# Projecting q in slot 3 of a group's pipeline instead of slot 8, with a ring of eight turned softmaxes

**Trace summary.** One profiled execution on the slowest core, in us unless ns is written; L12 is line 12 of the kernel. 1 busy time (PEld: TensorE's weight loads), 2 busy tenths in 40 slices (PEclk: granted clock), 3 DMA queues, 4 the chain that ended last, 5 costly groups with the idle time before them and its releaser, 6 DMA issues.

```text
span 428.2 us, 10938 instructions; the slowest of 8 cores (425.3 to 428.2 us)
## 1 busy us (share of the span) xinstructions
PE 398.4 (93%) x2729; PEld 262.5 (61%) x2729; DVE 386.0 (90%) x1499; ACT 339.3 (79%) x1074; POOL 359.7 (84%) x572
## 2 busy tenths in 40 slices
PE   5998798799999999999999999999999999989982
PEld 4676576667766666666666666666665655544420
DVE  4369779999999999999999999999989999888877
ACT  3366755578889898888888889888888877977983
POOL 6457634749999899999998999998889888989984
PEclk9999989999999999999999999999999999999998
DMA  5522201000011111111111011000000000010011
GB/s 166 92 65 66 58 15 48 25 2 28 26 49 52 49 51 52 51 50 51 51 51 43 10 51 51 26 26 27 25 28 27 26 26 27 25 52 25 26 50 49
DMA packets 11185, 18.40 MB, mean 43 GB/s; under 512 B 1267, under 2 KB 3059, under 8 KB 11124
## 3 DMA queue, kind: packets, MB, share of 16 engines
q1 hardware_dynamic: 10980, 17.51, 13.4%
q10 hardware_dynamic: 144, 0.20, 0.2%
HBM read 9.31 MB, written 8.39 MB: 41 GB/s over the span
## 4 chain that ended last, share of the span: by engine, by line
PE 68%; DVE 11%; ACT 7%; issue 7%; POOL 6%; DVEq 0%; ACTq 0%; POOLq 0%
PE pq L466 10%; PE px L512 10%; PE px L514 9%; PE px L513 9%; PE t L378 8%; PE t L429 5%; DVE acc L1054 4%; ACT prod L654 3%; PE t L384 3%; POOL xn L753 2%; DVE st L903 1%; PE pk L415 1%; PE px L466 1%; PE pq L401 1%; PE pq L403 1%
## 5 line engine op out<-in xcount | busy, mean ns | idle before, releaser
L654 ACT ACTIVATE prod<-px,gate 128x128 f32<-128x128 f32 x512 | 148.6, 395 | 13.8 <-PE px L514 12.7
L1054 DVE SCALAR_TENSOR_TENSOR acc<-px,gate,acc 128x128 f32<-128x128 f32 x312 | 107.2, 343 | 1.8
L512 PE MATMUL px<-we_h,x2h 128*128 128x512 f16 x256 | 96.9, 379 | 5.4 <-DVE acc L1054 3.0
L514 PE MATMUL px<-we_h,x2l 128*128 128x512 f16 x256 | 97.0, 379 | 0.0
L513 PE MATMUL px<-we_l,x2h 128*128 128x512 f16 x256 | 97.0, 379 | 0.0
L805 POOL TENSOR_TENSOR prod<-prod 128x1280 f32<-128x1280 f32 (+1 forms) x31 | 86.2, 2780 | 4.7 <-ACT prod L654 4.7
L753 POOL TENSOR_SCALAR xn<-xa,nmean,rs 128x128 f32<-128x128 f32 x128 | 55.4, 448 | 20.9 <-ACT rs L608 20.9
L770 POOL TENSOR_SCALAR xn<-x,nmean,rs 128x128 f32<-128x128 f32 x128 | 55.4, 447 | 0.2 <-ACT rs L608 0.2
L466 PE MATMUL pq<-mix,qt 128*128 128x256 f32 x224 | 54.3, 385 | 0.0
L813 POOL TENSOR_TENSOR prod<-prod 128x640 f32<-128x640 f32 (+1 forms) x31 | 46.0, 1483 | 0.1
L1054 DVE SCALAR_TENSOR_TENSOR acc<-px,gate,x 128x128 f32<-128x128 f32 x104 | 36.1, 347 | 10.5 <-PE px L514 9.9
(11 more groups left out here) (169 smaller groups left out, 971.5 us busy)
## 6 DMA issues: line engine op xcount, KB each, us to landing
xa<-in_x SPq DMA_DIRECT2D x32, 256.0 KB, 2.7
out<-acc SPq DMA_DIRECT2D x31, 256.0 KB, 2.0
prod<-in_L_ffn_expert_w SPq DMA_DIRECT2D x1, 512.0 KB
out<-acc SPq DMA_DIRECT2D x2, 128.0 KB, 1.7
wq<-in_L_conv_w_qkv ACTq DMA_DIRECT2D x1, 192.0 KB, 3.6
wo<-in_L_conv_w_out SPq DMA_DIRECT2D x1, 64.0 KB, 4.6
bo<-in_L_conv_b_out SPq DMA_DIRECT2D x1, 64.0 KB, 6.1
ln_s<-in_L_conv_ln_scale SPq DMA_DIRECT2D x1, 64.0 KB, 9.3
```

The lines of the kernel that those rows point to most:

```text
L512: mm(bank, hi, we_h[:, w], start=True, stop=False)
L514: mm(bank, lo, we_h[:, w], start=False, stop=True).then_inc(S["exps" if half else "expv"], 1)
L654: last = af(prod[:, m % 2, e, tile_of(t)], unit_bank(m, 2 * t + 1)[:, e * P:(e + 1) * P], ACT.Copy, scale=gate[:, m % 2, t, HALF + e:HALF ...
L1054: v.scalar_tensor_tensor(out=a, in0=unit_bank(m, 2 * t)[:, e * P:(e + 1) * P], scalar=gate[:, m % 2, t, e:e + 1], in1=x2[:, m % X2, tile_o ...
```

**Starting point.**

| what | value |
|---|---|
| time, median of 3 runs (range) | 429.11 us (428.85 to 430.66) |
| the profiled execution's own time | 429.99 us |
| its span on the slowest core (all cores) | 428.2 us (425.3 to 428.2) |
| busy over the span: PE, DVE, ACT, POOL | 398.4, 386.0, 339.3, 359.7 us |
| 24 to 28 us (k alone): PE, DVE, ACT, POOL | 4.00, 3.21, 2.81, 1.73 of 4 us |
| 44 to 50 us (k and q): the same | 5.20, 5.70, 5.49, 3.22 of 6 us |
| 200 to 280 us (all steps): the same | 80.00, 78.27, 71.13, 77.48 of 80 us |
| 330 to 360 us (q, attention, experts): the same | 28.48, 29.61, 24.13, 25.79 of 30 us |
| 376 to 400 us (attention, experts): the same | 21.41, 20.88, 19.52, 22.18 of 24 us |

**Computes.**

```python
# x: (32, 64, 64, 128) float32
def attention(x, w_qkv, w_out, b_out, ln_scale):      # x is already layer-normalised
    q, k, v = split(x @ w_qkv)                        # 4 heads of 32
    q = softmax(q, axis=head_dim) / sqrt(32)
    k = softmax(k, axis=tokens)                       # over the 4096 tokens of an image
    context = einsum('bnhd,bnhe->bhde', k, v / 4096)
    out = einsum('bhde,bnhd->bnhe', context, q) @ w_out + b_out
    return layernorm(out) * ln_scale

x = x + attention(layernorm(x), ...)
p = softmax(layernorm(x) @ router_w + router_b)       # 8 experts, the 2 likeliest are mixed
x = x + sum(gate_k * (layernorm(x) @ expert_w[k] + expert_b[k]) for k in top2(p))
```

**Modification.** The q steps move five slots earlier, from lags 8 to 10 to lags 3 to 5, and the attention stays at lag 11; the phases r8, r9 and r10 therefore begin at slots 3, 4 and 5, `fill` is gone, and `tail` begins at slot 37. The turned softmax qt waits up to six slots for the attention in a ring of eight instead of two, x1h and x1l need a ring of six instead of ten, and k uses the bank `pk` alone from the start. The orders within the phases are as before.

```diff
-EARLY_O, EARLY_K, EARLY_C, EARLY_P = 4, 10, 7, 7
+EARLY_O, EARLY_K, EARLY_C, EARLY_P = 4, 10, 7, 0
 LAG = dict(
-    st1=0, xn1=1, x1t=1, hi1=1, lo1=1, q=8, kt=2, qmax=8, qsub=8, qexp=9, qsum=9, qr=9, qn=10, qt=10, qtc=10,
+    st1=0, xn1=1, x1t=1, hi1=1, lo1=1, kt=2, q=3, qmax=3, qsub=3, qexp=4, qsum=4, qr=4, qn=5, qt=5, qtc=5,
...
-    "fill": dict(
-        pe=("prepare cv cturn mixp ket kt x1t ctx"),
-        act=("prepare kexp ke nmean rlog cnt cn shrink hi1 rexp"),
-        pool=("xn1 prepare"),
-        dve=("rk st1.0 st1.1 mix prepare bound lo1 csum cm"),
-    ),
...
-PHASES = [(0, 'boot'), (3, 'fill'), (8, 'r8'), (9, 'r9'), (10, 'r10'), (11, 'r11'), (12, 'r12'), (13, 'r13'), (14, 'r14'), (15, 'main'), (34, 'drain'), (42, 'tail')]
+PHASES = [(0, 'boot'), (3, 'r8'), (4, 'r9'), (5, 'r10'), (11, 'r11'), (12, 'r12'), (13, 'r13'), (14, 'r14'), (15, 'main'), (34, 'drain'), (37, 'tail')]
...
-    XA, QE, X2, XN, XH = 16, 4, 8, 4, 10
+    XA, QE, QT, X2, XN, XH = 16, 4, 8, 8, 4, 6
...
-        qn, qt = sb("qn", [P, 2, T * P]), sb("qt", [P, 2, T * P])
+        qn, qt = sb("qn", [P, 2, T * P]), sb("qt", [P, QT, T * P])
...
             def attend(m):
...
-                    last = mm(attention_banks(m)[:, t * 2 * P:(t + 1) * 2 * P], qt[:, m % 2, tile_of(t)], mix[:, b % 2, :], start=True, stop=True)
+                    last = mm(attention_banks(m)[:, t * 2 * P:(t + 1) * 2 * P], qt[:, m % QT, tile_of(t)], mix[:, b % 2, :], start=True, stop=True)
...
             def copy_qt(m):
                 act.wait_ge(S["qt"], m + 1)
-                at_least(act, S["o"], m - 1)
-                nc.scalar.copy(qt[:, m % 2, :], t1[:, :]).then_inc(S["qtc"], 1)
+                at_least(act, S["o"], m - QT + 1)
+                nc.scalar.copy(qt[:, m % QT, :], t1[:, :]).then_inc(S["qtc"], 1)
```

**Effect.** The edit cost 3.0% of the run time.

The changed kernel takes 442.77 us (median of 4 runs, 442.64 to 443.0) against 429.88 us before on the same chip: a ratio of 1.0301, 95% interval 1.0272 to 1.0331, so it is slower by 12.9 us. The profiled execution took 443.0 us and spans 441.2 us on its slowest core.

The account below looks back on a forecast made before the run. Early slots were bound by a round of about 6.2 us through q's single bank, the end by VectorE, then TensorE. 429.1 + 13 - 6.4 gave about 435.5 us, taken as 434.5 for overlap; 427.5 to 441, 8 times in 10.

Parts of the forecast that it names:

- the largest term: Slots 5 to 9: five rounds in slot 10's order, about 6.2 us each, take 31 us, 12 more.
- slot 10: Among slots 8 to 34, where q is present before and after: steady slots should keep their length.
- the end: Slots 35 to 41: VectorE bounds slots 35 to 38, without q TensorE at about 8.4 us; 6.4 us back.
- slots 3 and 4: Early slots ahead of slots 5 to 9: lose about 1 us together.
- an overlap that did not come: Early slots: part of the round overlaps better than the chain says, so 434.5 instead of about 435.5 us.
- a round through the single bank of q: Slots 5 to 9: the next q waits for the subtraction, last on VectorE; the round is about 6.2 us.
- The strongest way to the other side: Early slots like slot 9, 4.1 to 4.6 us each: start loses 4, end returns 8, near 425 us; faster 0.15.
- The steady slots: Slots 8 to 34, q present before and after, TensorE busy all the time: should keep their length.
- One bank for k: k's single bank is freed within the round and costs nothing more.

Follow-up runs that it names:

- Other orders with the same work: Changed kernel, slots 5 to 9: q's subtraction straight behind its maximum, 444.68 us; with TensorE's softmax turn and the statistics steps also moved earlier, 456.98 us.

**Why the prediction was right on the side and too small.**

The forecast was 434.5 us with 427.5 to 441, that is, 5.4 us more than before; measured were 442.77 us, 12.9 us more. The side, slower, was right, and so was the largest term. The steps that failed are its other terms, and all of them erred toward too fast a kernel: slot 10 was put down as unchanged and took 3.35 us more, the end was to return 6.4 us and returned 4.15, slots 3 and 4 with what is ahead of them were put at 1 us and took 2.05, and 1 us was taken off for an overlap that did not come. Times below are from the slowest core of each trace unless another is named.

**The main cause.** The kernel is slower because q's work now fills five early slots that hold too little else to hide it: slots 5 to 9 take 30.97 us instead of 19.17, 11.8 us more, which is nearly the whole of the 12.9 us (30.9 to 31.5 us on the eight cores, 19.2 before). The forecast put 12 us there, by adding up one round of slot 10's order (6.2 us a slot; measured were 6.1 to 6.3). The late scaling of the expert weights adds 3.35 us in slot 10, slots 3 and 4 with what is ahead of them add 2.05 us, and the end returns 4.15 us.

**What those 11.8 us are made of.** VectorE alone is busy 25.96 us in these slots where it was busy 16.11, so at least 25.96 - 19.17 = 6.8 us are lost with this work in them, in any order; that follows from the busy times, and no run took the work out. The rest is waiting: VectorE waited for ScalarE's copy of x1 ahead of everything else, and TensorE waited for VectorE's last results. With VectorE's order alone changed at two places (q's subtraction straight behind its maximum, and x1's remainder, that is, what the 16-bit copy of x1 loses, behind the steps that don't need it) the slots took 28.16 us: 2.8 us are the order's. The last 2.2 us were not settled. Other orders with the same work took 34.2 and 45.9 us, in part at a lower granted clock (0.90 and 0.78).

The forecast's mechanism, a round through the single bank of q, was right in length but half a truth. The next projection of q did wait for the subtraction, as it said (0.5 to 0.8 us in slots 7 to 9 of the changed kernel). But subtracting q early alone brought nothing, because a second round of the same length, through x1's remainder and the context's sum, took its place: on a core whose granted clock stayed at 1.00, slots 7 to 9 took 18.38 us with it, and 18.34 us in the changed kernel. With x1's remainder moved out of that round too, all five slots fell from 34.21 to 28.16 us, in part by the clock (0.90 with the one change, 1.00 with both). The second round runs through a shared bank: the context's sum of the first seven groups (slots 3 to 9) stayed in the bank in which q is turned, and q's turn moved from slot 10 to slot 5. Another bank for that sum was not tried.

The Trainium skill's page "Perfetto Trace Analysis", section "Optimization Strategy", advises to find the gaps between the slices of the engine that matters and what blocks it there. The trace agrees as far as it goes: the gap of 1.94 us on VectorE, ended by ScalarE's copy, was the one worth moving; the two orders that left it in place lost time.

**The step that was left out.** The forecast took every slot from 10 on, up to the end, as unchanged. Slot 10 took 9.74 us instead of 6.39 (8.9 to 10.2 us on the eight cores, 6.4 before). The scale of the expert weights is worked out in slot 9; that slot had an order of its own, with the preparation early on VectorE, and got one with the preparation last. ScalarE's two scalings (1.11 us each) then began 0.5 us ahead of the next slot's turn of x1 instead of 2.4 us, and TensorE waited 1.75 us behind them. TensorE's granted clock was 0.65 over the slot, partly at the lower of its two levels (1.2 GHz), and its busy time rose from 4.30 to 6.42 us; the lower clock began with x1's turn, ahead of that wait. With the two scalings cut to 8 columns the kernel took 438.27 us and slot 10 took 6.73 us.

Slot 11 changed as well, which the slowest cores do not show: before, it took 8.9 us on seven cores and 10.23 us on the slowest one; after, 10.2 to 10.8 us on seven of eight, and 10.20 us on the slowest one. With the scalings cut it took 8.9 us on all eight.

**The end: a wrong bound.** The forecast said that VectorE, busy 29.61 of 30 us, bounds slots 35 to 38, that TensorE would bound them at 8.4 us without q, and that 6.4 us come back over slots 35 to 41. Over slots 35 to 42 came 4.15 us. The deduction was wrong, not only the size: with VectorE's q work cut by 5.8 us in slots 35 to 39 of the kernel before, they took 48.82 us instead of 48.89. With the projection cut on TensorE they took 48.72 us. TensorE's wait of 0.5 us per slot for GpSimd's normalised q stayed in both runs; which chain is the longest was not settled.

The size could have been read without knowing that chain. Slots with q took 9.75 us before, and slots without it 8.90 us, in the order of the tail. With q moved by five slots, and the tail's order beginning at slot 37 instead of 42, five slots of the one kind give way to five of the other: 5 x (9.75 - 8.90) = 4.25 us, near the 4.15 us measured. In the traces five slots of 48.89 us became five of 44.94 us, and the three slots that follow q's last projection took 28.54 us instead of 28.74. How much of the return is q's absence and how much the tail's order was not tested; the slots that had lost q's projection but kept the old order took about 9.5 us in both kernels.

Here the trace is against a rule of the Trainium skill: the page "Perfetto Trace Analysis", section "Identifying the Most-Contended Engine", calls the engine with the highest occupancy the one to improve first. By occupancy (47.61 of 48.89 us) that was VectorE, and taking work from it changed nothing.

**The correction.** The forecast's sum was 435.5 us, and 1 us was taken off because the round would "overlap better". It did not: the round came out at its full length. With the terms as measured, the sum is 429.88 + 11.8 + 2.05 + 3.35 - 4.15 = 442.93 us, and 442.77 us were measured.

**What was right.** The steady slots kept their length: the attention of slot 33 is late by the same 17.2 us as the first. One bank for k costs nothing: with it alone the kernel took 429.76 us, a ratio of 1.0011 (0.9995 to 1.0026). The strongest way to the other side, early slots of 4.1 to 4.6 us, did not come about; even the best order tried here took 5.6 us a slot.

**What to carry to other kernels.**

In a software pipeline, moving a step to earlier slots moves its work from the drain to the fill; count what a fill slot costs by the round of waits that its order makes, and read what the drain returns from slots that already run without the step, in the order that they will have. A busy share of 97% need not mean that the engine sets the slot's length: cut the work once, alone, and see whether the slot shrinks. When slots are given an order that was made for another slot, look at every item in it, also at the one-time preparation that runs there.

**What was not expected of the hardware.**

With the same instructions in another order, five slots took from 28.2 to 45.9 us, with VectorE busy 26.0 us in both. The clock had a share in that. TensorE's granted clock over slots 5 to 9 was 1.00 in the changed kernel, where TensorE waited 1.09 and 0.80 us in slot 7, and in the best order; it was 0.90 and 0.78 in the two slower orders, with waits of up to 1.8 and 3.6 us. TensorE's busy time for the same matmuls rose with it, from 23.14 us in the changed kernel to 25.85 and 31.25 us, so a longer round went with a slower TensorE inside it.
